# Routing products on one engine, the last attention block summed on chip, and an unrolled search

**Trace summary.** How to read it: one execution, slowest core, us unless ns; L and a number is a source line. 1 busy time by engine, 2 the same in 40 slices (tenths; PEclk the granted TensorE clock), 3 DMA queues, 4 the chain that set the end, 5 groups by cost and what they waited for, 6 DMA issues and landing times. The chain is left out here.

```text
span 924.5 us, 16124 instructions
## 1 busy us (share of the span) xinstructions
PE 711.5 (77%) x6326; PEld 351.0 (38%) x6326; DVE 594.3 (64%) x1093; ACT 426.2 (46%) x870; POOL 272.9 (30%) x346
## 2 busy tenths in 40 slices
PE   4857979787547569899999999999988614648991
PEld 2435569676533012222223332232333311225771
DVE  5696843323284988889888888787754147663342
ACT  2432305332225019788788888876667500001220
POOL 2573665777546900000000000000100000044742
PEclk9875979999969559999999999999989957657996
DMA  5000314555233950300000000010001032001314
GB/s 175 1 11 34 104 31 138 181 168 159 81 121 123 125 62 1 92 7 6 4 4 28 6 2 6 6 29 6 9 6 32 11 102 103 0 7 49 124 59 150
DMA packets 32522, 54.58 MB, mean 59 GB/s; under 512 B 8449, under 2 KB 16577, under 8 KB 32450
## 3 DMA queue, kind: packets, MB, share of 16 engines
q1 hardware_dynamic: 24034, 38.11, 13.2%
q0 software_dynamic: 7264, 13.38, 7.7%
q10 hardware_dynamic: 1152, 2.10, 0.6%
HBM read 41.57 MB, written 14.09 MB: 60 GB/s over the span
## 5 line engine op out<-in xcount | busy, mean ns | idle before, releaser
L1620 ACT ACTIVATE probs<-st 128x512 f32<-128x512 f32 (+3 forms) x640 | 306.0, 531 | 128.4 <-PE st L1474 103.2
L1561 DVE TENSOR_REDUCE chunk_max<-max 128x2 f32<-128x1024 f32 x192 | 224.2, 1218 | 19.9 <-PE max L1435 18.9
L1493 PE MATMUL o_acc<-probs,v_all 128*9 128x256 f32 (+3 forms) x2816 | 175.9, 339 | 8.6 <-ACT xc_s L1612 6.4
L1435 PE MATMUL max<-kop,qop 48*128 48x512 bf16 (+3 forms) x576 | 103.4, 377 | 29.4 <-DVE chunk_max L1561 19.0
L1474 PE MATMUL st<-qop,kop 51*128 51x512 bf16 (+3 forms) x576 | 103.6, 356 | 10.6 <-ACT probs L1620 7.0
L1649 POOL CAST max_parts<-neg_max 128x16 bf16<-128x16 f32 x16 | 3.3, 204 | 333.6 <-DVE neg_max L1572 333.6
L1493 PEld LDWEIGHTS o_acc<-probs,v_all 128*9 128x9 f32 x2816 | 46.4, 89 | 89.3 <-issue 43.0
L1840 ACT ACTIVATE act_g<-g_ps 128x320 f32<-128x320 f32 x32 | 14.0, 438 | 126.7 <-PE u_ps L1802 126.7
L1474 PEld LDWEIGHTS st<-qop,kop 51*128 51x128 bf16 x576 | 28.0, 93 | 102.1 <-ACT probs L1620 93.2
L1435 PEld LDWEIGHTS max<-kop,qop 48*128 48x128 bf16 x576 | 26.8, 95 | 91.7 <-DVE chunk_max L1561 46.0
L959 POOL DMA_INDIRECT y_two<-y_rows,to_row x46 | 45.5, 989 | 23.2 <-issue 13.1
(11 more groups left out here) (310 smaller groups left out, 1107.7 us busy)
## 6 DMA issues: line engine op xcount, KB each, us to landing
wx<-in_wx SPq DMA_DIRECT2D x23, 578.0 KB, 4.1
qk_parts<-parts_sb SPq DMA_DIRECT2D x8, 384.0 KB, 2.5
qop<-qk_parts POOLq DMA_DIRECT2D x36, 64.0 KB, 7.6
h_rows<-hn SPq DMA_DIRECT2D x8, 256.0 KB, 2.4
xc_s<-y_two SPq DMA_DIRECT2D x8, 256.0 KB, 5.5
y_second<-y_two ACTq DMA_DIRECT2D x8, 256.0 KB, 6.0
y_two<-in_zeros SPq DMA_DIRECT2D x1, 2048.0 KB, 9.0
wgt<-in_wg SPq DMA_DIRECT2D x8, 256.0 KB, 2.8
```

The source lines that it names most:

```text
L1435: last = pe.matmul(bank[:, a, k * width:(k + 1) * width], S.qop[rows(a), 2 * i + p, blk(4 * g + r, 128)], S.kop[rows(a), 2 * i + p, TB * c ...
L1493: last = pe.matmul(o_ps[32 * j:32 * j + VW, start:stop], S.v_all[:, tile, QUAD * i + j, :], probs[:, s % NPROBS, j, start:stop], start=(fi ...
L1561: dve.tensor_reduce(own[:, r, 2 + c, p, :], bank[:, :, :], AX.X, ALU.max).then_inc(chunk_done, 1)
L1620: act.activation(probs[:, s % NPROBS, j, off:TB], st_ps[n % 3][:, off:TB], ACT.Exp, scale=DK ** -0.5).then_inc(st_free, 1)
```

**Starting point.**

- median of 3 runs: 925.39 us (924.77 to 926.03)
- the profiled execution: 926.29 us, span 924.5 us
- busy PE / DVE / ACT / POOL: 77% / 64% / 46% / 30% of the span
- mean granted TensorE clock: 0.876
- POOL's three gate products in the first map (L971): 109.28 to 120.08 us
- first gather of the last stage issued by POOL (L1969): 828.51 us

**Task.**

```python
# layer 0, after its attention: every token goes to its 2 best of 8 experts, plus one shared expert
probs = softmax(h @ Wg + bg);  scores, indices = top_k(probs, 2)
y = sum_e gate[:, e] * (gelu(h @ W1[e] + b1[e]) @ W2[e] + b2[e])
y = y + gelu(h @ Ws1 + bs1) @ Ws2 + bs2
x = x + gb * y
# layer 1: causal attention, 16 heads of 8
attn = softmax(where(causal, q @ k.T / sqrt(8), -1e9));  out = attn @ v
x = x + ga * out
# layer 1: experts with a capacity of 1.25 * 2048 / 8 = 640 rows, the best weights first
topw, topi = top_k(softmax(h @ router_w.T), 2);  topw /= topw.sum(-1) + 1e-6
order = lexsort((-fw, fe));  rank = position in the own expert;  keep = rank < capacity
eo = (silu(disp @ wg) * (disp @ wu)) @ wd
x = x + gb * scatter_add(eo * weight * keep)
```

**Patch.**

- In both maps DVE now computes all products of `in_chunk` with the tags, first the row tags, then, when the row map has been read, the gates' (`tag_gates`). POOL computes none. In the first stage the gates' map stands on PE behind the shared expert's last block, and DVE adds all four blocks of the shared expert behind `tag_gates`.
- The attention's gate `ga` is multiplied into the value weights and their bias (on POOL, in the GELU stage), no longer into the sums.
- The four units of the last attention block (`g == 0`) are not stored: PE transposes their sums out of SBUF with `turn_unit`, and DVE divides and adds them per unit.
- The search is unrolled in Python; its counts and the matrices of ones are bfloat16; five instead of six filler matmuls run on PE in a round.

```diff
+def tag_gates(dve, M, done):
+
+    for s in range(3):
+        dve.tensor_tensor(M.tagged[:, :, 2 + s, :], M.in_chunk[:, :, :], M.wide(M.gate_tags[:, s, :]), ALU.mult).then_inc(done, 1)
...
                 back_shared(2, u)
+            bias_shared(3)
+            for u in range(4):
+                back_shared(3, u)
             pe.wait_ge(gates_tagged, 3)
             pe.wait_ge(rows_ready, 1)
             gates_map(pe, M, gate_ps, mapped)
-            bias_shared(3)
-            for u in range(4):
-                back_shared(3, u)
...
-                dve.tensor_tensor(half(M.in_chunk, k), M.wide(M.chunk_f[:, blk(k, NTILE)], count=NTILE), M.chunks(S, NTILE),
-                                  ALU.is_equal).then_inc(in_chunk_ready, 1)
-            dve.wait_ge(in_chunk_ready, 2)
+            dve.tensor_tensor(M.in_chunk[:, :, :], M.wide(M.chunk_f[:, :]), M.chunks(S), ALU.is_equal).then_inc(in_chunk_ready, 1)
+            dve.wait_ge(in_chunk_ready, 1)
             for c in range(2):
-                link(dve.tensor_tensor(M.tagged[:, 0:NTILE, c, :], half(M.in_chunk, 0), M.wide(S.row_tags[:, c, 0:NTILE], count=NTILE), ALU.mult))
+                link(dve.tensor_tensor(M.tagged[:, :, c, :], M.in_chunk[:, :, :], M.wide(S.row_tags[:, c, :]), ALU.mult))
             for n in range(4):
                 in_part(dve, S, M, n).then_inc(tags_ready, 1)
-            add_shared(0)
-            add_shared(1)
             dve.wait_ge(mapped, 1)
             rows_from_map(dve, link, S, M, map_ps, rows_ready)
-            add_shared(2)
+            dve.wait_ge(gate_split, 4)
+            tag_gates(dve, M, gates_tagged)
+            for b in range(NB):
+                add_shared(b)
             dve.wait_ge(mapped, 2)
             gates_from_map(dve, M, gate_ps).then_inc(gates_ready, 1)
-            add_shared(3)
             dve.wait_ge(gates_ready, 1)
 
...
+            pool.wait_ge(S.qkv_in, 64)
+            pool.tensor_tensor(S.wqkv[:, 2, :], S.wqkv[:, 2, :], S.gate_rows[:, 3, :], ALU.mult).then_inc(S.v_gated, 1)
+            pool.tensor_tensor(S.bvB[:, :], S.bvB[:, :], S.gate_rows[:, 3, :], ALU.mult).then_inc(S.v_gated, 1)
             pool.wait_ge(sorted_0, 1)
             split_gates(pool, R, M, gate_split)
-            pool.wait_ge(in_chunk_ready, 2)
-            pool.wait_ge(S.maps_in, 48)
-            second = slice(NTILE, 2 * NTILE)
-            for c in range(2):
-                pool.tensor_tensor(M.tagged[:, second, c, :], M.in_chunk[:, second, :], M.wide(S.row_tags[:, c, second], count=NTILE),
-                                   ALU.mult).then_inc(tagged_1, 1)
-            for s in range(3):
-                pool.tensor_tensor(M.tagged[:, :, 2 + s, :], M.in_chunk[:, :, :], M.wide(M.gate_tags[:, s, :]), ALU.mult).then_inc(gates_tagged, 1)
             pool.wait_ge(S.h_stored, 16 * NB)
...
+            def turn_unit(u):
+                i = UNITS[u][0]
+                pe.wait_ge(o_free, u + 1)
+                if i == NQ - 1:
+                    pe.wait_ge(S.x_ready, 3 * NB - 1)
+                for t in range(4):
+                    last = pe.matmul(unit_sums(i)[:, t, :, :].rearrange("p j c -> p (j c)"), o_sb[:, u % 2, blk(t, 128)],
+                                     S.ident.rearrange("p (j c) -> p j c", c=32)[:, :, 0:VW], start=True, stop=True)
+                last.then_inc(unit_turned, 1)
+
...
-                dve.wait_ge(sums_in[g], 32)
-                link(dve.reciprocal(den[:, blk(g)], den[:, blk(g)]))
-                dve.scalar_tensor_tensor(num[:, blk(g)], num[:, blk(g)], S.mod[:, 6 + GA:7 + GA], den[:, blk(g)],
-                                         ALU.mult, ALU.mult).then_inc(divided, 1)
-                dve.wait_ge(o_turned, NB - g)
                 x = S.x_tok[:, blk(g, 4), :]
-                dve.tensor_tensor(x, x, o_turn_ps.rearrange("p (t d) -> p t d", d=D), ALU.add).then_inc(S.x_ready, 1)
+                if g:
+                    dve.wait_ge(sums_in[g], 32)
+                    link(dve.reciprocal(den[:, blk(g)], den[:, blk(g)]))
+                    dve.tensor_tensor(num[:, blk(g)], num[:, blk(g)], den[:, blk(g)], ALU.mult).then_inc(divided, 1)
+                    dve.wait_ge(o_turned, NB - g)
+                    dve.tensor_tensor(x, x, o_turn_ps.rearrange("p (t d) -> p t d", d=D), ALU.add).then_inc(S.x_ready, 1)
+                else:
+                    for i in range(NQ):
+                        dve.wait_ge(unit_turned, max(i + 1, NQ - 1))
+                        sums = unit_sums(i)
+                        link(dve.reciprocal(unit_inv[:, :, :], sums[:, :, :, DK]))
+                        link(dve.tensor_tensor(unit_out[:, :, :, :], sums[:, :, :, 0:DK],
+                                               unit_inv[:, :, :].unsqueeze(3).to_broadcast([128, 4, QUAD, DK]), ALU.mult))
+                        part = x[:, :, blk(i, QUAD * DK)].rearrange("p t (j d) -> p t j d", d=DK)
+                        last = dve.tensor_tensor(part, part, unit_out[:, :, :, :], ALU.add)
+                        if i < NQ - 1:
+                            link(last)
+                    last.then_inc(S.x_ready, 1)
...
+                if u >= NU - 2:
+                    act.wait_ge(unit_turned, u - NU + 3)
+                elif u >= 2:
                     act.wait_ge(o_out[u % 2], 64 * (u // 2))
...
-            total(NCAND, S.same_expert, NCAND)
-            with pe.Fori(1, ROUNDS) as r:
-                keep_busy(6)
-                total(r * NCAND + NCAND, S.same_expert, NCAND)
-            total(ROUNDS * NCAND + 1, S.same_expert, 1)
-            total(ROUNDS * NCAND + 2, S.earlier_tile, 1)
-            total(ROUNDS * NCAND + 3, S.earlier_tile, 1)
+            same_expert, earlier_tile = ones_16[:, 0, :], ones_16[:, 1, :]
+            pe.wait_ge(ones_ready, 1)
+            total(NCAND, same_expert, NCAND)
+            for r in range(1, ROUNDS):
+                keep_busy(5)
+                total(r * NCAND + NCAND, same_expert, NCAND)
+            total(ROUNDS * NCAND + 1, same_expert, 1)
+            total(ROUNDS * NCAND + 2, earlier_tile, 1)
+            total(ROUNDS * NCAND + 3, earlier_tile, 1)
...
-            with dve.Fori(0, ROUNDS) as r:
-
+            for r in range(ROUNDS):
                 for j in range(NCAND):
                     dve.tensor_scalar(reach[:, j, :], w_t[:, :], cand[:, j:j + 1].bitcast(F32), None, ALU.is_ge, ALU.add,
                                       accum_out=count[:, j:j + 1]).then_inc(counted, 1)
-
-                dve.tensor_tensor(next_cand[:, :], S.bits[:, bass.ds(r * NCAND + NCAND, NCAND)],
-                                  thr[:, :].to_broadcast([128, NCAND]), ALU.bitwise_or).then_inc(tloop, 1)
+                dve.tensor_tensor(next_cand[:, :], S.bits[:, blk(r + 1, NCAND)], thr[:, :].to_broadcast([128, NCAND]),
+                                  ALU.bitwise_or).then_inc(tloop, 1)
                 dve.wait_ge(totalled, r + 1)
-
                 dve.tensor_scalar(reached[:, :], total_ps[:, 0:NCAND], float(CAP), None, ALU.is_ge, ALU.add,
                                   accum_out=step[:, :]).then_inc(tloop, 1)
-                dve.wait_ge(tloop, r * 5 + 2)
-                dve.tensor_scalar(bits[:, :], step[:, :], S.consts[:, bass.ds(r + 392, 1)], None, ALU.mult).then_inc(tloop, 1)
-                dve.wait_ge(tloop, r * 5 + 3)
+                dve.wait_ge(tloop, 5 * r + 2)
+                dve.tensor_scalar(bits[:, :], step[:, :], float(2 ** (NBITS - ROUND_BITS * (r + 1))), None, ALU.mult).then_inc(tloop, 1)
+                dve.wait_ge(tloop, 5 * r + 3)
                 dve.tensor_tensor(cand[:, :], next_cand[:, :], bits[:, :].to_broadcast([128, NCAND]), ALU.bitwise_or).then_inc(tloop, 1)
                 dve.tensor_tensor(thr[:, :], thr[:, :], bits[:, :], ALU.bitwise_or).then_inc(tloop, 1)
-                dve.wait_ge(tloop, r * 5 + 5)
+                dve.wait_ge(tloop, 5 * r + 5)
 
...
             rows_from_map(dve, link, S, M, map_ps, rows_ready)
+            dve.wait_ge(gate_split, 4)
+            tag_gates(dve, M, gates_tagged)
```

More of the change, by code:

```diff
@@ L247, in _ @@
             sp.dma_start(S.b2s[:, :, :], A["bs2"]).then_inc(S.ws_in, 16)
-            sp.dma_start(S.maps[:, :], A["maps0"]).then_inc(S.maps_in, 16)
-            sp.dma_start(S.spare_row[:, :], A["spare_row"]).then_inc(S.maps_in, 16)
-            sp.dma_start(S.row_tags[:, :, :], A["row_tags"]).then_inc(S.maps_in, 16)
+            sp.dma_start(S.maps[:, :], A["maps0"]).then_inc(S.ws_in, 16)
+            sp.dma_start(S.spare_row[:, :], A["spare_row"]).then_inc(S.ws_in, 16)
+            sp.dma_start(S.row_tags[:, :, :], A["row_tags"]).then_inc(S.ws_in, 16)
             sp.dma_start(S.wqkv[:, :, :], A["wqkv"]).then_inc(S.qkv_in, 16)
@@ L305, in _ @@
                                  start=True, stop=True)
+            last = pe.matmul(logits_ps[:, 128:256], S.mod[:, 6 + GA:7 + GA].to_broadcast([128, 128]), S.ident, start=True, stop=True)
             last.then_inc(mod_mm, 1)
@@ L453, in out_weights @@
```

(70 more changed lines are left out.)

**Outcome.** New time over old: 0.973, so faster.

| | before | after |
|---|---|---|
| median of 4 runs | 925.71 us (924.77 to 927.71) | 901.01 us (897.44 to 904.63) |
| ratio of the times | | 0.973 (95% interval 0.968 to 0.978) |
| the profiled execution | 926.29 us, span 924.5 us | 897.44 us, span 895.6 us |
| mean granted TensorE clock in it | 0.876 | 0.889 |

The kernel became 24.7 us faster by the medians, and the interval of the ratio makes that 20 to 30 us. The profiled execution of after was the fastest of its four.

The account below looks back on a forecast made before the run. Four stretches bound by chains of small steps, not an engine's total: -6 - 11 + 1 - 7 - 3.5 = -26.5 us, 1 held back for POOL's gathers, giving 900 us, range 893 to 907.

Parts of the forecast that it names:

- The first map: First stage: one-hots 13.08 to 4.6 us without POOL's products; first tile's transposes at about 131.5 instead of 137.73, minus 6.
- That gain: First map's minus 6 us, counted in full in the sum; most of what the change removes should reach the end.
- The end of attention: Last copy to end of addition: 13.3 us to 2 with four short matmuls and three small DVE operations, minus 11.
- The turns of the earlier units: Attention: the three earlier units' turns stand in PE's queue and may cost 1 us.
- The search: Ten rounds, each 0.65 us shorter, minus 6.5; with three later totals, minus 7.
- the later totals: Three totals after the search's rounds, minus 0.5 us.
- The second map: Second map: one-hots 7.07 to 4.6 us and row products 1 us shorter, minus 3.5.
- POOL's gathers: Gathers held up by DVE's gate products; 1 us of the forecast gain held back for this.
- The strongest way to the other side: Unrolled search stalls on fetching, 3 us a round; turns hold attention as much; about 930 us; chance of slower 0.03.
- the hold of the attention: Within the way to 930 us: the units' turns hold the attention by as much again as the search's fetching stalls.

**Why the prediction was right.**

The main cause of the measured gain of 24.7 us (925.71 to 901.01 us) is that four chains of dependent steps, each of which the rest of its stage waits for, became shorter: the way of the last attention sums into `x_tok` (13.94 to 2.78 us), the search's rounds (37.43 to 29.09 us), the second row map, freed of the contention between DVE and POOL (12.22 to 8.63 us), and the first map up to the first expert tile (34.46 to 27.75 us), where that contention, put back alone, returns 2.78 of the 6.71 us. With the attention's end alone the kernel took 918.4 us, with the search alone 915.6, with the maps alone 917.1, each against 927.1 for the kernel before on the same chip. So no part carries the gain alone. The three gains by these medians, 8.7, 11.4 and 10.0 us, make 30.1, more than the 24.7 of the whole; each is uncertain by some 4 to 5 us, so whether the gains add up is read from the stretches of the traces, not from the medians.

- *The first map was forecast at minus 6, because DVE's one-hots and POOL's products hold each other up.* Right in size, -6.71 us, and the contention is there, but it was shown for part of the size alone. The one-hots took 4.63 us where 4.6 was forecast. With POOL's products put back beside them in the kernel after, the one-hots went from 4.63 to 9.41 us and the way from `in_chunk` to the first expert tile from 27.75 to 30.53, with DVE's instructions and their order unchanged. How the other 3.93 us come about stays open, as no run separates them: before, POOL also made half of the row products beside DVE, the shared expert's blocks stood in another order, and PE, after waiting 3.08 us for the last one-hot, ran for 8 us at a granted clock of 0.58, where 32 matmuls of the shared expert took 6.16 us against 3.84 after. Of these the forecast named only the order, as blocks run through without gaps. The Trainium skill, "SBUF — State Buffer", section "Who interferes with whom", says that a DVE instruction with two SBUF inputs contends with a GpSimd instruction that reads SBUF, and calls the port pair that the two share an exclusive lock. The trace of before agrees: a single one-hot took 1.21 us with POOL done and up to 3.67 us beside it, and the one that started at 110.33 us ended at 113.99, 1.08 us behind the end of POOL's product of 109.28 to 112.91. It was also right that PE's queue, at 115 to 116 us, and not DVE, then starts the map: DVE was done 8 us earlier than before, the rows came 4.7 us earlier.
- *That gain was to last through the expert tiles.* It did, within the scatter of these tiles: from the first transposes to the sums of the rows there were 119.15 us before and 119.79 after.
- *The end of attention was forecast at minus 11, from 13.3 to 2 us.* Right, -11.16. What went is the store and load through HBM, 7.26 us, and, on DVE, a reciprocal of 3.35 us over 512 columns in a layout where eight rows hold the same denominator, now 0.26 us over 16.
- *The turns of the earlier units were to cost 1.* They cost about 2: at a granted clock of 1.00 the last four units took 36.02 us with the turns (after) and 34.00 without them (the search alone changed). That after is only 0.93 us above the 35.09 of before, close to the forecast, is luck: the clock over these units was 0.95 there; with the attention's end alone, at 0.91, they took 38.40. Each turn is eight PE instructions, 1.08 us, between scores that ScalarE waits for.
- *The search was forecast at 0.65 us a round and 0.5 for the later totals, minus 7.* The mechanism was right, the size too small: 37.43 - 29.09 = 8.34, which is 0.83 a round, and 1.17 for the later totals, 9.5 together. The term that was mis-sized is the round: the steps between the sum's first use and the next comparison gave 0.55 us (1.22 to 0.67) and the sum itself 0.20, and the rounds that ran at the lower TensorE clock lost more: before, a round took 3.65 us at a granted clock of 1.00 and 3.86 at 0.50, and after it takes 2.90 to 2.91 at either, but for the first.
- *The second map was forecast at minus 3.5.* Right, -3.59. The way from `in_chunk` to the rows came back to exactly 12.22 us when POOL's products alone were put back, so here the contention is the whole cause.
- *POOL's gathers were to be held up by 1 us through DVE's gate products.* Right in kind, 0.3 in size: from the second row map to the first expert matmul there were 10.94 us before and 11.26 after.
- *The strongest way to the other side was that the unrolled code would stall on its fetching.* It did not: with the search alone changed, the ten rounds took 2.90 to 2.97 us each, 29.11 in all. The price of this way, 930 us, does not follow from its terms: ten stalls of 3 us on top of 900 make it already, without the hold of the attention that was to come on top.

The sum was forecast as -26.5, with 1 us held back, and the time as 900 us; measured were 901.01. That the two agree to 1 us is partly luck: the stretches add up to -29.7 us, mostly because the search gave 2.5 us more than forecast, and the medians differ by only 24.7. The profiled executions differ by 28.9 us, more than the medians, because that of after was the fastest of four. The four had mean granted clocks of 0.889, 0.886, 0.880 and 0.874, in the order of their times, 897.4, 898.7, 903.4 and 904.6 us. Where in the kernel the slower of them lose their 7 us stays open; the expert tiles and the attention, which the change doesn't touch, vary by 4.6 and 2.9 us between the six profiled executions, one of each kernel.

**What to carry to other kernels.**

Work given to POOL to unload DVE may cost DVE more than it saves: where both read SBUF at the same time, see what one DVE instruction takes with POOL silent and with POOL busy, and then move the products to another place; here DVE took those of the gates behind the row map. A chain of steps of 0.2 to 1 us each in which no engine is busy is shortened by taking out links (a trip through HBM, a layout that repeats a value eight times, the register loop around a search, as far as the timelines tell), and in the traces such gains from separate stretches add up. After removing one cost look at what starts the next step: the first row map came 4.7 us earlier by the 8 that DVE saved, since PE's queue held other matmuls ahead of it. And compare stretches of two traces at the same granted clock: the turns cost 0.9 us or 2.0 us, depending on which trace without them is taken.

**What the runs showed of the hardware that was not expected.**

- Some of POOL's indirect gathers got longer beside DVE's products. The first three gathers of the first map took 1.91, 1.02 and 1.29 us, all or in part under the gates' products, against 1.23, 0.95 and 0.95 before, when DVE had none there. In the second map the second one took 1.27 against 0.97, but the first 1.15 as before, although it too ran under the products. So the products are not shown to be the cause. The Trainium skill, "SBUF — State Buffer", section "Who interferes with whom", tells of a probe in which `tensor_tensor` did not stall DMA, and infers that it leaves free the write interface that the making of descriptors needs. The trace agrees in so far as no gather was longer by a whole product (1.69 us); three of these five were longer by 0.30 to 0.68 us.
- In the GELU experts' tiles it is POOL's rate of gathers and scatters that PE waits for: four of them a tile, one every 1.27 us or so, and two tiles of after start 5.05 us apart, at 214.13 and 219.18. Such a wait can cost a second time. A later tile of after in PE's timeline, and the next one:

```profile
225.67 0.44 PE L806 MATMUL shared<-consts_s,x_rows 128*128 128x128 f32 x2 [2.53 <-DMA x_rows<-h_rows,from_row]
225.94 3.45 PE L815 MATMUL hid<-x_slots,wx 128*128 128x256 f32 x8
...
231.35 1.89 PE L815 MATMUL hid<-x_slots,wx 128*128 128x256 f32 x8
```

After 2.53 us of waiting the same eight matmuls took 3.45 instead of 1.89 us, at a mean granted clock of 0.57 over the 4 us from 226, so mostly at the lower of its two levels, 1.2 GHz. Such tiles come at different places in different executions; that they make the 4.6 us by which this stretch varies is likely but not shown.
- The search no longer feels TensorE's clock: the mean granted clock was 0.74 in after and 0.62 with the search alone, and the ten rounds took 29.09 and 29.11 us. Before, a round with the float32 sum, two PE instructions, took 3.86 us at a granted clock of 0.50 and 3.65 at 1.00; the bf16 sum, one instruction, took 0.17 to 0.19 us at either.
